# A Mamba and expert kernel: loads on two queues, another order of work in the head and the first unit, expert weights requested ahead of the rows

## The edit

The weights of the input projection and convolution come over ScalarE's queue, the others over SyncE's, under separate semaphores. The copies of the transposed weights out of PSUM move from ScalarE to VectorE, and the transposes that unit 0's convolution does not need (output projection, A, b1) move behind unit 0's dt projections. TensorE gets idle bfloat16 products: 20 at the start, 6 ahead of unit 0's convolution, 10 ahead of the first pair. Unit 0's second z product stands behind its x projection. The first du half is stored by tile, two on each of two queues, spread by tile, and each tile is multiplied and scanned in turn. Unit 1's first convolution half moves behind the first two pairs, its z evacuations, logarithm and softplus steps to other steps of unit 0, and its normalization to the middle of unit 0's softplus. Two exponentials of a small scrap tile are added. The first three W1 loads are asked for before the wait for the listed rows.

```diff
@@ -359,37 +367,38 @@
 
             def store_du(u):
                 sp.wait_ge(s_du, 2 * u + 2)
-                after(sp, s_bu, QUADS * (u - 1))
+                after(sp, s_bu, QUADS * (u - 1) - 1)
                 for j in range(4):
                     sp.dma_start(du_d[u % 2].rearrange("h m c (j t) -> j (m c) h t", j=4)[j],
                                  du[32 * j:32 * j + 32, :, :]).then_inc(s_duw[u % 2], 16)
 
-            def store_first_du(h):
-                sp.wait_ge(s_du, h + 1)
+            def store_second_half():
+                sp.wait_ge(s_du, 2)
                 for j in range(4):
-                    sp.dma_start(du_d[0, h].rearrange("m c (j t) -> j (m c) t", j=4)[j], du[32 * j:32 * j + 32, h, :])\
-                        .then_inc((s_duw0, s_duw[0])[h], 16)
-
-            def spread_first_du():
-                sp.wait_ge(s_duw0, 64)
-                for j in range(4):
-                    sp.dma_start(flow[0][:, j, :], du_d[0, 0, 0, :, T * j:T * j + T].unsqueeze(0).broadcast_to([N, CH, T]))\
-                        .then_inc(s_dul0[j], 16)
+                    sp.dma_start(du_d[0, 1].rearrange("m c (j t) -> j (m c) t", j=4)[j], du[32 * j:32 * j + 32, 1, :])\
+                        .then_inc(s_duw[0], 16)
+
+            def store_first_half(j):
+                sp.wait_ge(s_du, 1)
+                sp.dma_start(du_d[0, 0].rearrange("m c (j t) -> j (m c) t", j=4)[j], du[32 * j:32 * j + 32, 0, :])\
+                    .then_inc(s_duw0[j], 16)
+
+            def spread_first_du(j):
+                sp.wait_ge(s_duw0[j], 16)
+                sp.dma_start(flow[0][:, j, :], du_d[0, 0, 0, :, T * j:T * j + T].unsqueeze(0).broadcast_to([N, CH, T]))\
+                    .then_inc(s_dul0[j], 16)
 
             load_x(0)
             few = nc.allow_non_contiguous_dma(reason="a few hundred elements")
             few.__enter__()
-            sp.dma_start(win_raw, in_proj_w.rearrange("(c p) d -> p c d", p=P)).then_inc(s_w, 16)
-            sp.dma_start(cw[:], conv_w.rearrange("(h p) a k -> p h (a k)", p=P)).then_inc(s_w, 16)
-            sp.dma_start(wxp_raw, x_proj_w).then_inc(s_w, 16)
-            sp.dma_start(wdt_raw, dt_proj_w.rearrange("(h p) r -> p h r", p=P)).then_inc(s_w, 16)
+            for dst, src in ((gam, ln_gamma), (bet, ln_beta)):
+                sp.dma_start(dst[:], src.unsqueeze(1)).then_inc(s_wx, 16)
+            sp.dma_start(wxp_raw, x_proj_w).then_inc(s_wx, 16)
+            sp.dma_start(wdt_raw, dt_proj_w.rearrange("(h p) r -> p h r", p=P)).then_inc(s_wx, 16)
+            sp.dma_start(alog_raw, A_log.rearrange("(g i) n -> g (i n)", i=CH)).then_inc(s_w, 16)
             sp.dma_start(wout_raw, out_proj_w).then_inc(s_w, 16)
-            sp.dma_start(alog_raw, A_log.rearrange("(g i) n -> g (i n)", i=CH)).then_inc(s_w, 16)
             sp.dma_start(b1_raw, b1.rearrange("e (k p) -> (e k) p", p=P)).then_inc(s_w, 16)
-            for dst, src in ((gam, ln_gamma), (bet, ln_beta)):
-                sp.dma_start(dst[:], src.unsqueeze(1)).then_inc(s_w, 16)
-            for dst, src in ((cb, conv_b), (dtb, dt_proj_b), (dsk, Dskip)):
-                sp.dma_start(dst[:], src.rearrange("(h p) -> p h", p=P)).then_inc(s_w, 16)
+            sp.dma_start(dsk[:], Dskip.rearrange("(h p) -> p h", p=P)).then_inc(s_w, 16)
             load_x(1)
             sp.dma_start(kc[:], consts).then_inc(s_w2, 16)
@@ -398,10 +407,12 @@
             few.__exit__(None, None, None)
             load_x(2)
             load_x(3)
-            store_first_du(0)
-            spread_first_du()
+            for j in ORDER[0:4:2]:
+                store_first_half(j)
+            for j in ORDER:
+                spread_first_du(j)
             spread_du(1)
-            store_first_du(1)
+            store_second_half()
             spread_du(2)
@@ -435,10 +446,6 @@
                 r = sp.value_load(tail[0:1, e:e + 1], min_val=0, max_val=(E * REGION - 1) * P)
                 sp.dma_start(xs[bass.ds(r, P), :], fills[:, e, :]).then_inc(s_tail, 16)
             sp.wait_ge(s_plan, 14)
-            sp.wait_ge(s_fill, 16)
-            sp.wait_ge(s_tail, 16 * E)
-            for b in range(B):
-                sp.wait_ge(s_scat[b], 128 * (UNITS // 2))
 
             def load_w1(n):
@@ -452,9 +459,16 @@
                 sp.dma_start(xg[:, n % 8, :], xs[bass.ds(r * P, P), :]).then_inc(e_g[n % 8], 16)
 
             for n in range(3):
+                load_w1(n)
+            sp.wait_ge(s_fill, 16)
+            sp.wait_ge(s_tail, 16 * E)
+            for b in range(B):
+                sp.wait_ge(s_scat[b], 128 * (UNITS // 2))
+            for n in range(3):
                 load_tile(n)
             for n in range(MAXT):
-                load_w1(n)
+                if n >= 3:
+                    load_w1(n)
                 if n + 3 < MAXT:
                     load_tile(n + 3)
@@ -588,9 +602,9 @@
                         front_rstd(j + 3)
                     if j == 0 and slot == 1:
                         front_rstd(2)
-                    if slot == (9 if j else 11) and late:
+                    if slot == 9 and late:
                         less_negative(j + 1)
-                    if slot == (10 if j else 12) and late:
+                    if slot == 10 and late:
                         delta_u(j + 1)
                     if slot == (5 if j else 7) and late:
@@ -671,27 +683,31 @@
 
         @block.tensor
         def _(pe):
+            def idle(times):
+                for _ in range(times):
+                    nc.tensor.matmul(bank[5][:], ones[:], idle_rhs[:])
+
+            pe.wait_ge(s_zero, 2)
+            idle(20)
             pe.wait_ge(s_k, 2)
+            for h in range(HALVES):
+                pe.wait_ge(s_tap, 4 * h + 4)
+                for k in range(TAPS):
+                    ins = nc.tensor.transpose(bank[h][:, P * k:P * k + P], wtap_raw[:, h, k, :], ident[:])
+                ins.then_inc(s_pT, 1)
+            pe.wait_ge(s_wx, 64)
+            for h in range(HALVES):
+                nc.tensor.transpose(bank[2][:, P * h:P * h + P], win_raw[:, 2 + h, :], ident[:])
+            for h in range(HALVES):
+                nc.tensor.transpose(bank[3][:, XP * h:XP * h + XP], wxp_raw[:, P * h:P * h + P], ident[0:XP, 0:XP])
+                ins = nc.tensor.transpose(bank[3][0:RANK, 256 + P * h:256 + P * h + P], wdt_raw[:, h, :], ident[:])
+            ins.then_inc(s_pT, 1)
             pe.wait_ge(s_xh, 1)
             for t in range(TT):
                 ins = nc.tensor.transpose(fbank[0][:, P * t:P * t + P], xhat[:, t, :], ident[:])
             ins.then_inc(s_ff, 1)
-            pe.wait_ge(s_tap, 8)
-            for h in range(HALVES):
-                for k in range(TAPS):
-                    nc.tensor.transpose(bank[h][:, P * k:P * k + P], wtap_raw[:, h, k, :], ident[:])
-            for h in range(HALVES):
-                nc.tensor.transpose(bank[2][:, P * h:P * h + P], win_raw[:, 2 + h, :], ident[:])
-                nc.tensor.transpose(bank[2][:, P * (2 + h):P * (3 + h)], wout_raw[:, P * h:P * h + P], ident[:])
-            for h in range(HALVES):
-                nc.tensor.transpose(bank[3][:, XP * h:XP * h + XP], wxp_raw[:, P * h:P * h + P], ident[0:XP, 0:XP])
-                nc.tensor.transpose(bank[3][0:RANK, 256 + P * h:256 + P * h + P], wdt_raw[:, h, :], ident[:])
-            pe.wait_ge(s_al, 1)
-            nc.tensor.transpose(bank[4][:, 0:32], alog_nc, ident[0:32, 0:32])
-            nc.tensor.transpose(bank[4][:, 32:64], b1_raw, ident[0:32, 0:32]).then_inc(s_pT, 1)
-            pe.wait_ge(s_pe, 8)
-            pe.wait_ge(s_k, 7)
-            pe.wait_ge(s_zero, 6)
+            idle(6)
+            pe.wait_ge(s_pe, 2)
 
             def front_bank(u, what):
 ...
 
-            def first_z():
+            def late_weights():
+                pe.wait_ge(s_w, 64)
+                pe.wait_ge(s_al, 1)
                 for h in range(HALVES):
-                    nc.tensor.matmul(dbank[h][:], wzT[:, h, :], hT[0][:, TAPS - 1:]).then_inc(s_z0, 1)
+                    nc.tensor.transpose(bank[2][:, P * h:P * h + P], wout_raw[:, P * h:P * h + P], ident[:])
+                nc.tensor.transpose(bank[3][:, 0:32], alog_nc, ident[0:32, 0:32])
+                nc.tensor.transpose(bank[3][:, 32:64], b1_raw, ident[0:32, 0:32]).then_inc(s_pT, 1)
+
+            def first_z(h):
+                pe.wait_ge(s_pe, 3)
+                nc.tensor.matmul(dbank[h][:], wzT[:, h, :], hT[0][:, TAPS - 1:]).then_inc(s_z0, 1)
 
             def proj_x(u, hs_):
 ...
             def spread_pair(R):
                 u, r = R // (STEPS // 2), R % (STEPS // 2)
                 if R == 0:
                     pe.wait_ge(s_silu, 1)
+                    pe.wait_ge(s_k, 7)
+                if R == 1:
+                    pe.wait_ge(s_pe, 8)
                 if r in (0, 8):
@@ -883,9 +910,9 @@
 
             def first_host(g):
                 if g == 2:
-                    conv_u(1, 1, (0, 1))
+                    conv_u(1, 0, (0, 1, 2, 3))
```

(132 more changed lines are left out.)

## What the kernel has to compute

```python
# x: (2, 2048, 128); D_INNER 256, D_STATE 16, 4 taps, DT_RANK 64
h = layernorm(x) * gamma + beta
u, z = split(h @ in_proj_w.T)                     # 256 channels each
uc = silu(depthwise_conv4(u) + conv_b)
dt, Bm, Cm = split(uc @ x_proj_w.T)               # 64, 16, 16
delta = softplus(dt @ dt_proj_w.T + dt_proj_b)
state = exp(delta * A) * state + delta * Bm * uc  # A = -exp(A_log), a scan over 2048 steps
y = ((state * Cm).sum(n) + uc * D) * silu(z)
x = layernorm(2 * x + y @ out_proj_w.T)
# 8 experts, top 2 of softmax(x @ Wg + bg), p their probabilities
eo[e] = gelu(x @ W1[e] + b1[e]) @ W2[e] + b2[e]
out = layernorm(x + sum_k p[k] * eo[idx[k]])
```

## The kernel as it stood

| | us |
|---|---|
| median of 3 runs (lowest, highest) | 849.78 (842.19, 851.03) |
| the profiled execution's own time | 848.51 |
| its span | 846.8 |
| VectorE busy | 669.9 (79%) |
| TensorE busy | 617.6 (73%) |
| GpSimd busy | 562.4 (66%) |
| ScalarE busy | 430.9 (51%) |
| scans, 256 | 312.5 |
| inflows of four tiles, 63 | 142.7 |
| one normalization of 512 rows on ScalarE (4 activations) | 1.66 |
| one table load on ScalarE | 1.28 |

### Profiler output for the unedited kernel

The page is one execution under the profiler, slowest core; times in us unless marked ns, Lnnn a source line. Parts: engine busy times, 40 slices in busy tenths (PEclk is TensorE's granted clock), DMA queues, the critical chain, the costliest instruction groups (busy, mean ns, idle before and its releaser), DMA issues. The chain is left out here.

```text
span 846.8 us, 12505 instructions
## 1 busy us (share of the span) xinstructions
PE 617.6 (73%) x3020; PEld 295.7 (35%) x3035; DVE 669.9 (79%) x1339; ACT 430.9 (51%) x891; POOL 562.4 (66%) x540
## 2 busy tenths in 40 slices
PE   3777886887887878888787767676407988898910
PEld 2222221322222222322222122122307878887810
DVE  3067878999999999999998999999134777677654
ACT  4527675477566566566656534242104444444424
POOL 5216683696799889888889679868652554445443
PEclk9878996999999999999999678577558999999975
DMA  3065528478479758557648456660015666665646
GB/s 86 0 173 121 128 55 187 103 168 173 100 170 238 178 139 191 129 129 183 149 100 193 109 134 156 156 145 27 29 58 151 170 164 169 171 168 160 170 127 187
DMA packets 60390, 117.39 MB, mean 139 GB/s; under 512 B 8816, under 2 KB 37296, under 8 KB 52256
## 3 DMA queue, kind: packets, MB, share of 16 engines
q1 hardware_dynamic: 56000, 107.60, 52.8%
q0 software_dynamic: 4320, 8.99, 3.3%
HBM read 100.21 MB, written 16.35 MB: 138 GB/s over the span
## 5 line engine op out<-in xcount | busy, mean ns | idle before, releaser
L536 POOL TENSOR_TENSOR hc<-hs,Crep 128x1024 f32<-128x1024 f32 x128 | 300.7, 2356 | 108.1 <-DVE hs L1326 85.7
L1326 DVE TENSOR_TENSOR_SCAN hs<-bank,state,flow 128x512 f32<-128x512 f32 x256 | 312.5, 1266 | 20.0 <-ACT bank L1094 14.2
L1094 ACT ACTIVATE bank<-bank,negA 128x512 f32<-128x512 f32 x256 | 164.2, 659 | 201.7 <-PE bank L768 200.1
L768 PE MATMUL bank<-delta,sel 64*128 64x512 f32 x512 | 164.2, 722 | 95.3 <-DVE hs L1326 95.3
L1316 DVE TENSOR_TENSOR flow<-flow,bank 128x2048 f32<-128x2048 f32 x63 | 142.7, 2266 | 8.5 <-DMA flow<-du_d 8.5
L1225 ACT ACTIVATE flow<-bank,b1T 128x128 f32<-128x128 f32 x284 | 81.2, 368 | 84.4 <-PE bank L954 71.3
L768 PEld LDWEIGHTS bank<-delta,sel 64*128 64x128 f32 x512 | 43.4, 206 | 191.5 <-DVE hs L1326 161.3
L954 PE MATMUL bank<-flow 128*128 128x128 f32 x568 | 81.8, 288 | 20.2 <-issue 14.3
L658 POOL DMA_INDIRECT results<-flow,idn x71 | 69.8, 983 | 33.7 <-issue 33.7
L954 PEld LDWEIGHTS bank<-flow 128*128 128x128 f32 x568 | 70.3, 195 | 32.5 <-issue 23.7
L777 PE MATMUL bank<-hc,kc 128*32 128x512 f32 x512 | 74.5, 658 | 6.6 <-POOL hc L536 6.6
(11 more groups left out here) (186 smaller groups left out, 790.9 us busy)
## 6 DMA issues: line engine op xcount, KB each, us to landing
flow<-du_d SPq DMA_DIRECT2D x63, 1024.0 KB
flow<-L_ffn_W SPq DMA_DIRECT2D x71, 256.0 KB
xg<-xs SPq DMA_DIRECT2D x71, 66.0 KB
hs<-results SPq DMA_DIRECT2D x16, 256.0 KB, 4.6
du_d<-du SPq DMA_DIRECT2D x28, 128.0 KB
xin<-L_attn_x SPq DMA_DIRECT2D x8, 256.0 KB, 3.5
out<-hc SPq DMA_DIRECT2D x8, 256.0 KB, 2.7
results<-flow,idn POOLq DMA_INDIRECT x71
```

The source lines that it names most:

```text
L536: nc.gpsimd.tensor_tensor(hc[:, Q % 2, two, :], hs[:, Q % 2, two, :], Crep[u % 3][:].unsqueeze(1).broadcast_to([P, 2, T]), ALU.mult).then_ ...
L768: ins = nc.tensor.matmul(dbank[2 * odd + i][:], sel[rows, odd, q % 4, :], delta[u % 2][rows, q // 4, :])
L1094: nc.scalar.activation(dbank[G % 4][:], dbank[G % 4][:], ACT.Exp, scale=negA[:, ch:ch + 1]).then_inc(s_ex, 1)
L1326: nc.vector.tensor_tensor_scan(hs[:, Q % 2, j, :], dbank[G % 4][:], flow[Q % 3][:, j, :], state[:, Q // QUADS % 2, Q % QUADS, j:j + 1], AL ...
```

## A guess before measuring

Bound by VectorE, nearly full in the scan phase, and TensorE, pacing the expert phase. Gains of 12 + 3.7 + 0.5 + 3.3 = 19.5 us, less one for new collisions, gave 831 us, range 824 to 840.

## Measured

Run time went down by 3.0%.

The changed kernel takes 822.86 us in the median (821.29 to 824.33), the kernel before 849.62 us (842.19 to 851.03). The ratio is 0.970, with a 95% interval of 0.967 to 0.974. The profiled execution took 822.21 us over a span of 820.4 us, against 846.8 us before.

The account below looks back on a forecast made before the run.

Parts of the forecast that it names:

- VectorE is then nearly full, so the shift is carried on.: Scan phase after unit 0's early stalls: VectorE has almost no idle time, so time gained earlier persists; no size of its own.
- A later stall behind the logarithm gives 0.5 us: Scan phase, after the wait in unit 0: a VectorE stall behind the logarithm shrinks, gaining 0.5 us.
- the 1 us set aside for new collisions: Whole kernel: one us discounted from the summed gain of 19.5 us for new collisions.
- The head, 12 us forecast: Serial chain from the start through the first scans: shortened by together about 12 us at the second quad.
- Idle products ahead give 3.0 us: Unit 0's convolution, half at granted clock 0.50: idle TensorE products ahead of it gain 3.0 us.
- With the taps on a second load queue: Head: taps on a second queue and VectorE copying start the first convolution at 12 us, not 18.76; 6.8 us gained.
- About 3.7 us go: Unit 0: of VectorE's 3.95 us wait for a decay behind z evacuations and silu, about 3.7 us go.
- W1, 3.3 us forecast: Start of the experts: earlier W1 loads remove the first hidden product's 2.84 us wait and some issue time, 3.3 us.
- The counter-case: Expert phase: TensorE's clock granted less after idle products, 0.3 us more per tile, 21 us, ending at 852; slower 0.01.

## Looking back

### Why the forecast had the direction right and the size too small

Eight quads of four tiles make a unit, and quad 8 is unit 1's first. "du" is the product of delta and u, which goes through DRAM to be spread over the partitions.

- **Main cause.** The gain of 26.4 us in the profiled spans is made up of 13.5 us from the head and unit 0 (still there at quad 7), 8.4 us at the first inflow of unit 1, 1.7 us in unit 1, 1.9 us at the start of the experts and 0.9 us elsewhere. The head has its share because a serial chain got shorter: the first scan moved from 57.6 to 42.1 us. The 8.4 us are a wait of VectorE for unit 1's du, which fell away because the steps that make du were moved ahead.
- **The step that failed: "VectorE is then nearly full, so the shift is carried on."** It was carried on, but VectorE was not full. It stood 8.26 us at 122 to 130 us for the spread of unit 1's du. GpSimd computed that du only after the 13th of the unit's 16 multiplications, behind a reciprocal root for unit 3, and a store and spread of 11 us follow. The moved softplus steps were priced at 0.5 us, for a stall behind the logarithm, and at nothing for this wait. With those steps put back in the changed kernel the time was 827.0 us, and the wait stood there again with 8.48 us; moved alone in the kernel before, they made it 838.6 us instead of 848.1. The costliest groups of the page showed it all along: 8.5 us idle ahead of the inflows, released by the DMA.
- **"A later stall behind the logarithm gives 0.5 us"** had the wrong sign. The lead over the kernel before fell by 3.1 us there, from 16.6 us at quad 2 to 13.5 at quad 7. Of this 1.6 us is the price of the moved steps, as it came back with them put back; about 1.5 us stayed lost even then, as waits for decays in quad 3, so the 1 us set aside for new collisions was too little. In the kernel before, the same moved steps cost 4.3 us. ScalarE does the copy of C and the logarithm with two table loads in a row, and the added log met a busy GpSimd and took 2.9 us, not 1.2. The price is worth paying for 8.4 us.
- **The head, 12 us forecast, 12.7 us measured** at the second quad. The size was right: the convolution began 6.9 us earlier (6.8 forecast) and was 3.0 us shorter (3.0 forecast). Two of the reasons were not. *"Idle products ahead give 3.0 us"*: the convolution took 7.03 us against 10.05, but without the idle products it took 7.11 us and the kernel 822.4 us. What is left as the reason is the order of work, read across kernels that differ in more than this, from one trace each: without idle products the transposes end 1.05 us ahead of the convolution, and full clock is granted from 10.8 us, ahead of its start at 12.1. In the kernel before they end 4.2 us ahead of it, and the clock fell to 0.50 at 17.9 us, in that standstill. With 2.36 us between them the convolution began slow as well, but there the clock rose for the first time at 23.0 us, so this run does not say what a shorter standstill does. The Trainium skill, in "TensorE: Matmul & The Clock Gate", section "The HAM clock gate (the 'warmup' mystery)", has the default as throttled and activity as what releases it. The trace of the kernel before agrees: behind the standstill the granted clock was 0.50, and from 24.7 us, in the same convolution, 1.00. *"With the taps on a second load queue"*: with all loads on one queue the first scan came at 41.7 us. The separate waits are enough. And the convolution had been waiting for GpSimd's selects, done at 18.66 us, longer than for the copies; with that one wait moved in the kernel before, it started 1.9 us earlier and the kernel took 845.3 us.
- **"About 3.7 us go" of the wait in quad 1**: 3.9 us went, but only for a while. With unit 1's z evacuations put back at their old steps, 1.7 us of it returned, were made up by quad 4, and the time was 822.7 us.
- **W1, 3.3 us forecast, 1.9 us measured.** The wait of 2.8 us for W1 went, but the row load is issued 1.1 us later behind the three W1 loads. With W1 behind the rows the kernel took 825.2 us.
- **The counter-case**, a lower clock in the expert phase at 0.3 us more per tile, did not come: from the first hidden product to the end of the span it was 208.0 us before and 207.3 us after, and it was longest, with 210.5 us, in the profile of the kernel without the idle products.

So the total missed by 8 us as a balance of errors: 8.4 and 1.7 us that no term held, against 3.6 us too much for the logarithm and 1.4 us too much for W1.

Left open: the 1.7 us in unit 1, where two waits of 0.56 and 0.94 us behind decays fell away. They also fell away, to 0.3 us or less, with the softplus steps put back and with the selects' wait moved, so they hang on neither; a shift between the engines is all that I can name. The head was not undone as a whole: its 12.7 us are read from the timelines, two of its parts (idle products, second queue) cost next to nothing when removed, and the storing and scanning by tile was not tried alone.

### What to carry to other kernels

A mean of busy time over a phase hides the one place where an engine stands still: take the largest idle time in the table of groups and find its instant before calling an engine full. For a value that goes through DRAM, count back from its first use (here 11 us for store and spread, and the slots of the engine that makes it) and place the steps by that. Before crediting an addition such as idle products or a second queue, ask which wait ended last at that point, as moving work closer together may do the same. And where two kernels take the same time, compare their start times stage by stage, as a gain and a loss of some microseconds can cancel.

### What was not expected of the hardware

One small VectorE instruction stands at the start of a difference of 4 us. In unit 6, `taken` adds two 128x32 tensors. VectorE and GpSimd in the changed kernel:

```profile
439.65 3.06 DVE L1427 TENSOR_TENSOR taken<-oh 128x32 bf16<-128x32 f32 x1
...
439.32 0.96 POOL L593 DMA_INDIRECT xs<-xn,pos  x1 [0.30 <-issue]
440.30 2.35 POOL L550 TENSOR_TENSOR hc<-hs,Crep 128x1024 f32<-128x1024 f32 x1
```

The same in the kernel without idle products:

```profile
440.77 0.19 DVE L1424 TENSOR_TENSOR taken<-oh 128x32 bf16<-128x32 f32 x1
...
440.47 0.96 POOL L593 DMA_INDIRECT xs<-xn,pos  x1 [0.30 <-issue]
441.45 4.70 POOL L550 TENSOR_TENSOR hc<-hs,Crep 128x1024 f32<-128x1024 f32 x2
```

In the first it ends with GpSimd's multiplication, in the second it is done ahead of it. The Trainium skill, in "SBUF — State Buffer", section "SBUF: two separate sides", says that VectorE with two SBUF inputs and GpSimd take a shared port pair as an exclusive lock, that whichever starts first has it for its whole instruction, and that the other blocks fully. For the added log the trace agrees: GpSimd's addition ran from 78.70 to 81.07 us, the added log began at 79.24 us and ended at 82.14, that is 1.07 us behind it, and took 2.90 us instead of 1.20. For the small add only the sizes agree, with 3.06 against 0.19 us. It began ahead of the multiplication in both kernels, by 0.65 and 0.68 us, and 0.33 and 0.30 us into the indirect DMA, so these rows do not show why it was held in one and not in the other.

From quad 45 to quad 53 it took 69.4 us in the profiles of the kernel before and of the changed one, and 65.4 us in the two profiles where the add was not held, without the idle products and with the softplus steps moved alone. The add itself is 2.9 of these 4 us. The 4 us are most of what the kernel with the softplus steps moved alone took less than its forecast (838.6 against 844 us), as its profile shows it. A collision like this makes single profiles of the same stretch differ by more than some of the edits above.

A second thing concerns the granted clock. In the kernel with the selects' wait moved, the windows of the convolution's slow part read:

```profile
17.00:22.00 5.00, 5.00 (x6) 2.07 (x7) 1.69 (x4) 2.63 (x5) 4.44 (x9) 1.00 0.00 0
```

Six passes in 5.00 us are 0.83 us each. In the kernel before, seven in 5.64 us (0.81 us each) go with a granted clock of 0.50, but here the column reads 1.00: this trace has no clock record before 23.0 us, and the column shows 1.00 where there is none. In the head the duration of a pass is the surer sign.
